# The setup of a four-layer graph kernel: transposes ahead of a weight fold, folds ahead of the second transposes, no dummies

**Profile.** How to read it: one execution, slowest core, us unless ns; L and a number is a source line. 1 busy time by engine, 2 the same in 40 slices (tenths; PEclk the granted TensorE clock), 3 DMA queues, 4 the chain that set the end, 5 groups by cost and what they waited for, 6 DMA issues and landing times.

```text
span 128.0 us, 2907 instructions; the slowest of 8 cores (126.6 to 128.0 us)
## 1 busy us (share of the span) xinstructions
PE 116.1 (91%) x1039; PEld 92.6 (72%) x1039; DVE 104.3 (81%) x330; ACT 78.7 (62%) x152; POOL 51.1 (40%) x71
## 2 busy tenths in 40 slices
PE   5959989998999998999996999999999997999960
PEld 5948356543766588979996799999874444999950
DVE  0665988799899899993999789999989798799880
ACT  4045667886856576799617369900576589979500
POOL 2479374999999943510473000006620000000130
PEclk9999999999999999999999999999999999999999
DMA  2797999994899999991000000000000000000041
GB/s 80 150 239 97 115 157 158 137 127 83 164 127 186 186 193 179 148 199 33 0 5 0 0 0 0 5 0 5 3 0 0 0 0 0 5 0 5 0 139 35
DMA packets 24881, 9.47 MB, mean 74 GB/s; under 512 B 21408, under 2 KB 23584, under 8 KB 24864
## 3 DMA queue, kind: packets, MB, share of 16 engines
q1 hardware_dynamic: 23296, 6.95, 33.0%
q0 software_dynamic: 1152, 2.10, 11.7%
q10 hardware_dynamic: 416, 0.20, 0.5%
HBM read 5.57 MB, written 0.52 MB: 48 GB/s over the span
## 4 chain that ended last, share of the span: by engine, by line
PE 53%; DVE 21%; ACT 8%; DMA 5%; issue 5%; POOL 3%; SPq 1%; DVEq 0%; POOLq 0%; ACTq 0%
DMA w_early<-in_early 5%; DVE weighed_late L1766 4%; PE turned L1138 3%; PE scores L1138 3%; ACT hn L1293 3%; PE scores L673 2%; PE scores L675 2%; PE scores L674 2%; PE out_ps L1138 2%; DVE z L1766 2%; DVE scores L1685 2%; POOL rstd L743 2%; PE out_ps L849 2%; PE spare L924 1%; ACT src_lo L1356 1%
## 5 line engine op out<-in xcount | busy, mean ns | idle before, releaser
L1293 ACT ACTIVATE hn<-xs,norm_bias,rstd 128x128 f32<-128x128 f32 x20 | 8.5, 484 | 17.0 <-POOL norm_bias L750 16.9
L743 POOL TENSOR_TENSOR rstd<-var_eps,minus_half 128x4 f32<-128x4 f32 (+2 forms) x12 | 9.9, 826 | 10.6 <-DVE minus_mean L1563 10.5
L775 POOL TENSOR_TENSOR src_lo<-probs,src_hi 128x1024 f16<-128x1024 f32 x6 | 12.8, 2132 | 0.5
L849 PE MATMUL out_ps<-ident 128*128 128x128 f32 x76 | 11.4, 316 | 1.6 <-POOL ident L733 1.6
L828 POOL TENSOR_TENSOR xs<-xs,upd 128x256 f32<-128x256 f32 x2 | 1.5, 752 | 27.1 <-ACT upd L1414 27.1
L849 PEld LDWEIGHTS out_ps<-ident 128*128 128x128 f32 x76 | 10.9, 230 | 1.6 <-POOL ident L733 1.6
L1442 ACT ACTIVATE probs<-z,exp_bias 128x1024 f32<-128x1024 f32 x8 | 9.2, 1152 | 3.9 <-DVE exp_bias L1495 3.9
L1356 ACT ACTIVATE src_lo<-scores 128x512 f32<-128x512 f32 x12 | 7.1, 592 | 5.2 <-DVE scores L1685 5.2
L1432 ACT ACTIVATE squares<-code,minus_half 128x1024 bf16<-128x1024 f16 x8 | 9.3, 1159 | 0.6
L1685 DVE COPY_PREDICATED scores<-code,scores 128x512 f32<-128x512 int16 x12 | 8.3, 689 | 1.5 <-PE scores L675 1.2
L1505 DVE CUSTOM_DVE_ANT_0 z<-scores,src_lo 128x512 f32<-128x512 f32 x12 | 8.3, 688 | 0.8 <-ACT src_lo L1356 0.5
(11 more groups left out here) (326 smaller groups left out, 376.3 us busy)
## 6 DMA issues: line engine op xcount, KB each, us to landing
code<-in_adj POOLq DMA_DIRECT2D x8, 256.0 KB, 9.2
xs<-in_x SPq DMA_DIRECT2D x2, 256.0 KB, 4.0
w_later<-in_later SPq DMA_DIRECT2D x1, 384.0 KB, 7.5
w_early<-in_early SPq DMA_DIRECT2D x1, 256.0 KB, 7.0
out_x<-xs SPq DMA_DIRECT2D x2, 128.0 KB, 2.2
w_early<-in_early SPq DMA_DIRECT2D x1, 195.5 KB, 7.0
codeT<-code SPq DMA_TRANSPOSE x8, 3.4
out_x<-xs ACTq DMA_DIRECT2D x1, 128.0 KB, 2.1
```

What stands on the lines that cost most here:

```text
L743: ins = nc.gpsimd.tensor_tensor(rstd[:, b:e], var_eps[:, b:e], minus_half[:, b:e], ALU.pow)
L775: nc.gpsimd.tensor_tensor(lo, probs[:, t % 2, :], hi, ALU.subtract).then_inc(crossed_lo, 1)
L849: nc.tensor.matmul(bank[:, 0:P], ident[:, :], ident[:, :], start=True, stop=True)
L1293: ins = nc.scalar.activation(hn[:, r, :], xs[:, r, :], ACT.Relu, scale=rstd[:, r:r + 1], bias=norm_bias[:, r:r + 1])
```

**Timings so far.**

| | us |
|---|---|
| time, median of 3 (129.6 to 130.01) | 129.93 |
| the profiled execution's own time | 129.79 |
| span of its slowest core (core 7) | 128.0 |
| spans of cores 0 to 7 | 127.3, 127.5, 127.8, 127.0, 127.3, 127.6, 126.6, 128.0 |
| TensorE busy on core 7 | 116.1 (91%) |
| VectorE busy | 104.3 (81%) |
| ScalarE busy | 78.7 (62%) |
| GpSimd busy | 51.1 (40%) |

**Computes.**

```python
h = jnp.maximum(_layernorm(x, axis=-1), 0.0)
# layer 0 on h
src = x @ qw.T + qb
dst = x @ kw.T + kb
val = x @ vw.T + vb
scores = jnp.einsum('bnd,det,bme->bnmt', src, a, dst)
s = jnp.take_along_axis(scores, jnp.clip(edges, 0)[..., None], axis=-1)[..., 0]
s = jax.nn.leaky_relu(s, NEG_SLOPE)
att = jax.nn.softmax(s, axis=-1)
out = att @ val
return out @ pw.T + pb
```

**Change tried.** Only the list of steps of the setup changes. The first transposes stand ahead of m's fold. The high half of the first transposes (on ScalarE) stands ahead of the norm of tile 4, which ScalarE does; VectorE still does the norm of tiles 5 to 7 before the low half. The folds of v and of m_bias stand ahead of the second transposes, and the dummies there (three in the list, six instructions in the trace) are left out.

```diff
     on_act, on_dve = norm(0, *g1)
-    order += norm(0, *g0) + [("fold", "m"), ("fill",) + t0, on_dve, on_act]
-    order += [("empty",) + t0, ("split", "m"), ("fold", "v"), ("warm", 3, (0, 0, 4), OUT)]
-    order += [("fill",) + t1, ("fold", "m_bias"), ("split", "m_bias")]
+    order += norm(0, *g0) + [("fill",) + t0, ("fold", "m"), on_dve, ("empty",) + t0, on_act]
+    order += [("split", "m"), ("fold", "v"), ("fold", "m_bias"), ("split", "m_bias"), ("fill",) + t1]
     order += [("fill",) + d0, ("fill",) + q0[0], ("empty",) + t1, ("fill",) + d1]
```

**Outcome.** The edit hardly moved the run time (-0.48%).

The changed kernel takes 129.32 us (median of 8 runs, 129.07 to 129.75), where the kernel before took 129.92 (8 runs beside it, 129.6 to 130.36). The ratio is 0.9952, with a 95% interval of 0.9931 to 0.9973: 0.60 us faster.

The account below looks back on a forecast made before the run. TensorE was taken to bound the setup on the slowest core. Core 7 losing about 1.05 us and a core like core 1 perhaps 0.35 made the slowest fall about 0.75, to 129.2 us, range 128.6 to 129.8.

Parts of the forecast that it names:

- The two paths, and what leaves each: Setup: on late-weight core 7 dst starts about 1.05 us earlier; on early-weight core 6 only m_bias's fold of 0.34 leaves.
- The slowest core decides, so the whole is less than 1.05: Core 7 (span 128.0) loses about 1.05 us, a core like core 1 (127.5) perhaps 0.35.
- its 0.75: The forecast fall of the slowest core in all, about 0.75 us.
- The first transposes into the wait for the weights: Setup on TensorE: first tiles are ready at 8.03, weights at 8.81, so the first transposes (0.44) leave the chain.
- The gain stays behind the setup: Layer 0's loop is a chain of TensorE, VectorE and ScalarE without a DMA wait, so most of the gain should stay.
- The stated risk, late m_hi and m_lo: On cores with early weights, late m_hi and m_lo would start src 0.5 us later, making the time 130.4.
- The clock: Setup: granted clock was 1.00 on all cores; the folds fill TensorE about where the dummies did.

**Why the prediction was right, and where its reasons were thin.**

The main cause of the measured 0.60 us is that TensorE has less to do on the way to the first scores: six dummy products (0.67) are gone, and m_bias's fold (0.34) stands ahead of the second transposes, where it can fill TensorE's wait for the norm of tiles 5 to 7, and no longer behind them. With just these two steps, and m's fold still ahead of the first transposes, the kernel took 129.42 us against 129.95 (ratio 0.9957, 0.9932 to 0.9982). On cores whose weights land late the way is TensorE's own queue, from m's fold or from v's on, and the dummies stood in it. On the others it is the norm of tiles 5 to 7, and m_bias's fold stood behind it. The distance from the end of that norm to the first score product of tile 0 ("the lag") fell from a mean of 3.72 to 3.14 us over the eight cores, 0.58 less.

- **The two paths, and what leaves each: borne out, with a third path left out.** The prediction said that core 7, bound by the weights, would start dst near 10.8 in place of 11.88, 1.05 earlier. In the traced execution after the change core 7 was no longer such a case: its weights landed about 1.1 earlier (7.7 after, 8.8 before), its norm of tiles 5 to 7 ended 0.54 later (10.55 after, 10.01 before), and dst started at 11.31. Counted from the norm its lag went from 4.13 to 3.01, 1.12 less, but the kinder landings have a share in that, so its closeness to 1.05 is luck. The working itself still holds as an estimate from rows: with the weights at 8.81 the folds would end between 10.06 and 10.33 (m's fold takes 0.44 right behind the transposes and 0.70 after an idle wait), and the norm at 10.01 lets dst start at 10.78. Cores bound by that norm were to gain 0.34, and went from 3.37 to 3.01 or 3.02. What the prediction left out is the path from the norm of tiles 0 to 3 through TensorE, with tile 4's norm on ScalarE close beside it: it held five of the eight cores, with lags of 3.12 to 3.19.
- **The slowest core decides, so the whole is less than 1.05: right, but its 0.75 was not worked out.** The two values given, 128.0 less 1.05 and 127.5 less 0.35, leave a slowest core at 127.15, which is 0.85 less and not 0.75. Core 1 (127.5) was also taken for one with early weights, but its chain before starts at the landing of their second half, at 8.91, and its lag was 3.55, so more than 0.35 was to be had there. The measured 0.60 lies near 0.75 partly by luck, as which core is the slowest differs from execution to execution, by its tail as much as by its setup. The mean of the eight spans, on which no single core decides, fell from 127.35 (29 runs) to 126.81 (8 runs), 0.55 less.
- **What the pieces are worth alone: not resolved.** With the dummies alone taken out the kernel took 129.78 against 129.95 (ratio 0.999, 0.9966 to 1.0014), with m_bias's fold alone moved 130.00 (ratio 0.9995, 0.9968 to 1.0022). Both together gave 0.53, more than the 0.12 that the two medians add up to, but with intervals of about 0.3 to either side this difference isn't shown in time. In the traces it has a reason: with the fold alone moved, three of four cores with early weights kept a lag of 3.39 or 3.40, because TensorE's queue, with the dummies in it, had become as long as the way over the norm.
- **The first transposes into the wait for the weights: overrated in the sum.** The prediction let their 0.44 leave the chain. With m's fold back ahead of them, and tile 4's norm back ahead of the high half, the kernel took 129.42 us against 129.32, a difference that these runs can't tell from none; the mean lag was 3.24 against 3.14. On core 7 after the change it brought nothing, as the weights had landed at about 7.7 and m's fold waited behind the transposes until 8.84. It can take 0.44 out where the first part of the weights is late: with it undone, the two such cores had lags of 3.75 and 3.77, where the highest is 3.40 after the change. But the landings differ between these executions, and on the second of the two cores v's fold waited for the second part of the weights until 9.7 in any case. It costs a little elsewhere: the five cores with lags of 3.12 to 3.19 compare with five at 3.00 to 3.08 when it is undone. On them m's fold stands behind the norm of tiles 0 to 3, and tile 4's norm behind the high half; the runs don't part the two.
- **The gain stays behind the setup: right, without the discount that "most of it" made.** Twenty-four more dummies lengthened the lag by a mean of 2.90 us and the kernel by about as much (3.09 by the medians, 2.90 by the mean spans). From the first score product to the last reciprocal of the kernel it is 109.85 to 110.05 us on every core of three executions whose setups ended between 12.65 and 16.65.
- **The stated risk, late m_hi and m_lo: it didn't come.** On core 2 after the change m_lo began at 10.67 and took 0.41, and src began at 11.53, right behind dst on TensorE. The other half of that sentence, tile 4's norm behind hT_hi on ScalarE, came closer: on core 2 it ended at 10.31, 0.16 behind VectorE's norm.
- **The clock.** The granted clock was 1.00 (2.4 GHz) from 4.7 to 18 us on all eight cores after the change, as before, though the dummies are gone and TensorE waits up to 1.55 us at the first transposes and 0.46 at the second. On core 2 it was 0.50 (1.2 GHz) from 126.5 to the end at 127.7, with TensorE idle there and its last product behind it. The Trainium skill, in "TensorE: Matmul & The Clock Gate" (section "What's actually happening"), says that the clock is full while the array is kept busy and half by default. This trace agrees with both, in the setup and in the tail. Dummies stand ahead of the first transposes in every run here, so none shows the clock of a setup without any.
- **The costs on TensorE.** An f32 product of 128 columns (v's fold) takes 0.22 in the chain, an f16 one of 256 columns 0.11, so f32 costs four times as much per column. "FP8 and Floating Point Precision" of the Trainium skill (section "TensorE Precision Notes") gives four passes for true f32; the rows agree. m_bias's fold doesn't follow its columns: two products of one column each take 0.34.

What stays open: whether the first transposes ahead of m's fold bring anything in time, and how the gain divides between the dummies and m_bias's fold. It would take a difference of 0.1 us to be resolved, and the runs of one kernel spread over 0.7 us and more.

**What to carry to other kernels.**

When paths of nearly the same length meet at one step, and the landing of inputs decides on each core which is longer, work out for each shortened path which one is the next behind it. Here neither 0.67 us off one nor 0.34 off another brought a gain alone that could be measured, and both together brought about 0.5. Look at such a change by the distance between two events inside the same core, as a single span hides it, but set the mean of the spans over many runs beside it: the distances of one traced execution depend on when its inputs landed, and with the dummies alone left out they fell by 0.33 where the mean span didn't fall. Before discounting an early gain, look for two events that frame the rest; if their distance is the same on every core, the gain passes whole.

**What the runs showed that I had not expected.**

- The stretch from the first score product to the last reciprocal has the same length on all cores, 109.85 to 109.93 us before and 109.85 to 109.89 after, although the loads of the adjacency and the DMA transposes run through it. The scatter of the spans comes from the two ends. At the front the first score product moves between 13.07 and 14.14 (before). At the tail, from the start of that reciprocal to the end of the span, it is 3.3 to 4.7 us in the executions before and after, with no clear relation to the setup on these sixteen cores. After the change the slowest core by span was core 2, with a tail of 4.56, while core 7 had the latest setup (13.55) and a tail of 4.2.
- The landing of the same weights differed by over 2 us between cores of one execution: m's fold began at 6.65 on core 4 and at 8.85 on core 7 before.
